# Moving the self products and the key-weight products of a graph and attention layer to the start of its second gather

**Trace summary.** One profiled execution on the slowest core, in us unless ns is written; L12 is line 12 of the kernel. 1 busy time (PEld: TensorE's weight loads), 2 busy tenths in 40 slices (PEclk: granted clock), 3 DMA queues, 4 the chain that ended last, 5 costly groups with the idle time before them and its releaser, 6 DMA issues.

```text
span 2163.9 us, 34254 instructions
## 1 busy us (share of the span) xinstructions
PE 2032.2 (94%) x12526; PEld 1899.5 (88%) x12526; DVE 1293.5 (60%) x2391; ACT 701.2 (32%) x1011; POOL 954.1 (44%) x893
## 2 busy tenths in 40 slices
PE   6898997776799999999999999999999999999997
PEld 5776675345699999999999999999999999999995
DVE  5884665655455656655556565555565655556565
ACT  2111332432233333333333333333333333333342
POOL 2443444760244544444445444444454444444434
PEclk9999998575899999999999999999999999999999
DMA  4445665861121121111111211121112111211121
GB/s 149 156 169 177 235 241 179 270 190 51 48 82 63 63 85 77 66 62 70 73 62 62 91 71 66 62 78 65 62 62 98 66 64 62 81 62 62 44 87 44
DMA packets 52072, 208.66 MB, mean 96 GB/s; under 512 B 6284, under 2 KB 10412, under 8 KB 36914
## 3 DMA queue, kind: packets, MB, share of 16 engines
q1 hardware_dynamic: 38738, 164.42, 21.0%
q0 software_dynamic: 13280, 43.53, 6.5%
HBM read 184.83 MB, written 23.09 MB: 96 GB/s over the span
## 4 chain that ended last, share of the span: by engine, by line
PE 81%; DVE 6%; DMA 4%; issue 4%; POOL 3%; ACT 2%; SPq 0%; DVEq 0%; POOLq 0%; ACTq 0%
PE ps L1179 23%; PE ps L1181 23%; PE ps L1180 23%; PE ps L1374 5%; DMA msg<-h_table,row_i 3%; PE ps L1427 3%; POOL tile_val L499 2%; PE ps L1244 1%; ACT wr_h L590 1%; DVE msg_l L776 1%; PE ps L1245 1%; DVE wr_l L776 1%; DMA wr_raw<-in_w_rel_t 1%; ACT msg_h L590 0%; DVE ht_l L776 0%
## 5 line engine op out<-in xcount | busy, mean ns | idle before, releaser
L1179 PE MATMUL ps<-z_h,w_h 128*128 128x314 f32 x2048 | 641.2, 313 | 3.8 <-DVE acc L1036 3.8
L1181 PE MATMUL ps<-z_h,w_l 128*128 128x314 f32 x2048 | 630.1, 308 | 0.0
L1180 PE MATMUL ps<-z_l,w_h 128*128 128x314 f32 x2048 | 627.6, 306 | 0.0
L525 POOL TENSOR_TENSOR w_l<-w_raw,w_h 128x512 fp32r<-128x512 f32 x256 | 335.0, 1336 | 224.2 <-ACT w_h L590 219.9
L1179 PEld LDWEIGHTS ps<-z_h,w_h 128*128 128x128 f32 x2048 | 386.5, 189 | 5.8 <-DVE acc L1036 3.9
L1180 PEld LDWEIGHTS ps<-z_l,w_h 128*128 128x128 f32 x2048 | 387.4, 189 | 0.2
L1181 PEld LDWEIGHTS ps<-z_h,w_l 128*128 128x128 f32 x2048 | 385.8, 188 | 0.0
L552 POOL TENSOR_TENSOR prob<-prob,srec 125x400 f32<-125x400 f32 x160 | 136.6, 853 | 486.8 <-DVE srec L1059 486.8
L1036 DVE TENSOR_TENSOR acc<-acc,ps 128x314 f32<-128x314 f32 x512 | 239.3, 478 | 124.6 <-PE ps L1181 124.5
L685 ACT ACTIVATE prob<-prob 125x400 f32<-125x400 f32 x160 | 86.0, 538 | 528.3 <-DVE prob L1055 528.3
L569 POOL TENSOR_TENSOR zacc<-zacc,zsq 128x628 f32<-128x628 f32 x128 | 197.4, 1542 | 134.7 <-ACT zsq L710 134.7
(11 more groups left out here) (225 smaller groups left out, 3435.9 us busy)
## 6 DMA issues: line engine op xcount, KB each, us to landing
w_raw<-in_wz_w SPq DMA_DIRECT2D x64, 1024.0 KB, 4.8
wq_raw<-in_wq_t SPq DMA_DIRECT2D x32, 1024.0 KB, 6.7
h_table<-hout SPq DMA_DIRECT2D x80, 250.0 KB
wr_raw<-in_w_rel_t SPq DMA_DIRECT2D x17, 1024.0 KB, 9.0
brow<-bqk_rows SPq DMA_DIRECT2D x32, 195.3 KB
wkv<-in_w_kv SPq DMA_DIRECT2D x4, 1024.0 KB
brel<-in_b_rel SPq DMA_DIRECT2D x16, 250.0 KB
msg<-h_table,row_i POOLq DMA_INDIRECT x166, 5.4
```

The source lines that it names most:

```text
L525: pool.tensor_tensor(w1_l[f][:, h, :], w1_raw[:, h, :], w1_h[f][:, h, :].bitcast(F32), ALU.subtract).then_inc(S["w1_lo"], 1)
L1179: pe.matmul(dst, lh, rh, start=start, stop=False)
L1180: pe.matmul(dst, lh, rl, start=False, stop=False)
L1181: return pe.matmul(dst, ll, rh, start=False, stop=stop)
```

**Old kernel.**

- median of 3 runs: 2164.55 us (2162.84 to 2166.67)
- the profiled execution: 2165.67 us, span 2163.9 us
- TensorE busy: 2032.2 us (94%), mean granted clock 0.957
- VectorE, ScalarE, GpSimd busy: 60%, 32%, 44%
- 400 to 425 us: TensorE busy, granted clock: 16.84 of 25 us, 0.57
- 650 to 700 us: TensorE busy, granted clock: 50.00 of 50 us, 1.00

**Task.**

```python
N, E, D, R = 625, 10000, 512, 8
xn = layernorm(x)
h_self = xn @ W_self.T + b_self
H_all = einsum('rod,nd->rno', W_rel, xn) + b_rel[:, None, :]     # 16 tables of 625 x 512
msg_to_heads = H_all[rel, tails]
msg_to_tails = H_all[rel + R, heads]
agg = segment_sum(msg_to_heads, heads, N) + segment_sum(msg_to_tails, tails, N)
x = x + relu(h_self + agg)
# then a feed-forward block: k, v = rms(x) @ Wkv_w; w = silu(k @ aw1_w + aw1_b) @ aw2_w ... ; 32 units of attention and a wide MLP
```

**Modification.**

1. The self products leave the place between tables 7 and 8 and come last, after table 15. The bias row of the self part opens the five accumulation banks at block 44 (`self_bias`), and the first gather's 83 tiles are spread evenly over blocks 44 to 79 instead of two a block from block 41 and five at the end.
2. The key-weight products come right after the self products, before the first tile of the second gather.
3. Loads: the key weights (2 MB) get their own place, in space that the first query and MLP weights use later, and are loaded during table 4. The 4 MB of `wkv` and the 2 MB of `wq_raw0` and `w1_raw` are loaded when 8 tiles of the second gather are left; before, the key weights and `wkv` were loaded in pieces during the second gather, and the other two during tables 3 and 5.
4. Block numbers are loaded into registers 8 tiles at a time in the first gather too.
5. Waits: GpSimd starts a step of the sort on `tile_hot` alone, and TensorE waits for `lane_hot` itself; the gather no longer waits for `msg_hi`, only for `msg_lo`, which comes after it.

```diff
+    raw_at = whole.at
     wq_raw0 = whole.put("wq_raw0", [128, HU, D])
     w1_raw = whole.put("w1_raw", [128, HU, FH])
+    wkt = Shelf(raw_at).put("wkt", [128, G, D])
...
-    TABLES = tuple(range(R)) + (R2,) + tuple(range(R, R2))
-    SELF = R
-    TILES_AT = [8 * NB + 1 + t // 2 if t < 2 * (8 * NB - 1) else 2 * R * NB - 1 for t in range(MD)]
-    KEYS_AT = MD + MD // 2
+    FIRST_AT = R * NB + 4
+    TILES_AT = [FIRST_AT + t * (R2 * NB - FIRST_AT) // MD for t in range(MD)]
+    RL = 8
...
-            if j == 3:
-                sp.dma_start(wq_raw0[...], wq_t[0]).then_inc(wq_in[0], 16)
-            if j == 5:
-                sp.dma_start(w1_raw[...], wz_w1[0, 0]).then_inc(S["w1_in"], 16)
+            if j == 4:
+                sp.dma_start(wkt[:, :, :], wk_t).then_inc(S["lm_in"], 16)
...
         sp.wait_ge(S["table_mm"], NB * (R2 + 1))
-        for g in range(G):
-            sp.wait_ge(S["seg_mm"], MD + 2 * (g + 1))
-            sp.dma_start(wkt[:, g, :], wk_t[:, g, :]).then_inc(S["lm_in"], 16)
+        sp.wait_ge(S["a1_mm"], 1)
+        sp.wait_ge(S["seg_mm"], 2 * MD - MR)
         for kb in range(KB):
-            sp.wait_ge(S["seg_mm"], MD + 2 * G + 8 * (kb + 1))
             sp.dma_start(wkv[:, kb, :], w_kv[:, kb, :]).then_inc(S["kv_in"], 16)
+        sp.dma_start(wq_raw0[...], wq_t[0]).then_inc(wq_in[0], 16)
+        sp.dma_start(w1_raw[...], wz_w1[0, 0]).then_inc(S["w1_in"], 16)
...
-            pool.wait_ge(S["hots_ready"], 2 * (q + 1))
+            pool.wait_ge(S["hots_ready"], 2 * q + 1)
...
-                    pool.wait_ge(S["msg_hi"], t + 1 - MR)
                     pool.wait_ge(S["msg_lo"], t + 1 - MR)
...
-            if i == SELF:
+            if i == R:
                 unpack(1)
-                continue
-            for n in range(NB * table_no(i), NB * (table_no(i) + 1)):
+            for n in range(NB * i, NB * (i + 1)):
...
         def sort(q):
+            pe.wait_ge(S["hots_ready"], 2 * q + 2)
...
+        def self_bias():
+            pe.wait_ge(S["unpacked"], 2)
+            pe.wait_ge(S["bself_hi"], 1)
+            for b in range(NB):
+                pe.matmul(ps[0:RB, b, :], ones_r[:, :], bself_h[:, :], start=True, stop=False)
...
         def segments(ts):
-            if ts:
-                blocks = tile_blocks(ts[0] // MD, ts[0] % MD, len(ts))
-                for t, block_of in zip(ts, blocks):
-                    segment(t, block_of)
+            for t in ts:
+                d, n = t // MD, t % MD
+                if n % RL == 0:
+                    block_regs[d] = tile_blocks(d, n, min(RL, MD - n))
+                segment(t, block_regs[d][n % RL])
...
-            if i == SELF:
-                pe.wait_ge(S["unpacked"], 2)
+            if i == R2:
                 for b in range(NB):
                     block_mm(i, b, ps[0:RB, b, :], False).then_inc(S["table_mm"], 1)
-                ...
                 continue
...
+                if n == FIRST_AT:
+                    self_bias()
                 segments(ts)
-        for n in range(0, MD, MR):
-            segments([MD + m for m in range(n, min(n + MR, MD))])
-            if n <= KEYS_AT - MD < n + MR:
-                keys_weights()
+        keys_weights()
+        segments(range(MD, 2 * MD))
```

More of the change, by code:

```diff
@@ L99, in build_layer @@
     colc = whole.put("colc", [128, C_END])
+    raw_at = whole.at
     wq_raw0 = whole.put("wq_raw0", [128, HU, D])
     w1_raw = whole.put("w1_raw", [128, HU, FH])
+    wkt = Shelf(raw_at).put("wkt", [128, G, D])
+    assert whole.at - raw_at == 4 * G * D
     kf = whole.put("kf", [128, G, L])
@@ L139, in build_layer @@
     wkv = late.put("wkv", [128, KB, 2 * G * DK])
-    wkt = late.put("wkt", [128, G, D])
     assert late.at <= graph.at
@@ L274, in spread @@
         return ap.unsqueeze(len(shape) - 1).to_broadcast(shape)
-    TABLES = tuple(range(R)) + (R2,) + tuple(range(R, R2))
-    SELF = R
-    def table_no(i):
-        return i if i < SELF else i - 1
     SORT_AT = [2 * NB + 1 + q * (6 * NB - 1) // SQ for q in range(SQ)]
-    TILES_AT = [8 * NB + 1 + t // 2 if t < 2 * (8 * NB - 1) else 2 * R * NB - 1 for t in range(MD)]
-    KEYS_AT = MD + MD // 2
+    FIRST_AT = R * NB + 4
+    TILES_AT = [FIRST_AT + t * (R2 * NB - FIRST_AT) // MD for t in range(MD)]
+    RL = 8
     def over_units(eng, step):
@@ L341, in next_wr @@
                 sp.wait_ge(S["wr_lo"], i + 1)
-                load_wr(TABLES[i + 2], i % 2)
+                load_wr(i + 2, i % 2)
         next_wr(0)
-        for i in range(R2 + 1):
-            if i == SELF:
-                next_wr(i + 1)
-                continue
-            j = table_no(i)
+        for j in range(R2):
             for b in range(NB):
                 if b == 3:
-                    next_wr(i + 1)
+                    next_wr(j + 1)
                 sp.wait_ge(S["hout_ready"], NB * j + b + 1)
@@ L358, in _ @@
                 load_brel(j + 2, j % 2)
-            if j == 3:
-                sp.dma_start(wq_raw0[:, :, :].rearrange("p h d -> p (h d)"), wq_t[0]).then_inc(wq_in[0], 16)
-            if j == 5:
-                sp.dma_start(w1_raw[:, :, :].rearrange("p h d -> p (h d)"), wz_w1[0, 0]).then_inc(S["w1_in"], 16)
+            if j == 4:
+                sp.dma_start(wkt[:, :, :], wk_t).then_inc(S["lm_in"], 16)
             if j == 6:
@@ L369, in _ @@
         sp.wait_ge(S["table_mm"], NB * (R2 + 1))
-        for g in range(G):
-            sp.wait_ge(S["seg_mm"], MD + 2 * (g + 1))
-            sp.dma_start(wkt[:, g, :], wk_t[:, g, :]).then_inc(S["lm_in"], 16)
+        sp.wait_ge(S["a1_mm"], 1)
+        sp.wait_ge(S["seg_mm"], 2 * MD - MR)
         for kb in range(KB):
-            sp.wait_ge(S["seg_mm"], MD + 2 * G + 8 * (kb + 1))
             sp.dma_start(wkv[:, kb, :], w_kv[:, kb, :]).then_inc(S["kv_in"], 16)
+        sp.dma_start(wq_raw0[:, :, :].rearrange("p h d -> p (h d)"), wq_t[0]).then_inc(wq_in[0], 16)
+        sp.dma_start(w1_raw[:, :, :].rearrange("p h d -> p (h d)"), wz_w1[0, 0]).then_inc(S["w1_in"], 16)
         sp.wait_ge(S["agg_mm"], NB)
@@ L633, in _ @@
             for t in range(MD):
-                if i > SELF and TILES_AT[t] // NB == table_no(i):
+                if TILES_AT[t] // NB == i:
                     split_msg(t)
         for t in range(MD, 2 * MD):
+            if t == MD + MR:
+                hi_a1()
             split_msg(t)
-            if t == KEYS_AT + MR:
-                hi_a1()
         act.wait_ge(S["ln_var"], 2)
@@ L810, in drain @@
                 dve.wait_ge(brel_in[k], 16 * (j // 2 + 1))
-            dve.wait_ge(S["table_mm"], n + 1 if j < SELF else n + 1 + NB)
+            dve.wait_ge(S["table_mm"], n + 1)
             if j >= 2:
@@ L894, in _ @@
             drain(n)
-        for i in range(2, R2 + 1):
+        for i in range(2, R2):
             split_wr(i + 1)
-            if i == SELF:
+            if i == R:
                 unpack(1)
-                continue
-            for n in range(NB * table_no(i), NB * (table_no(i) + 1)):
+            for n in range(NB * i, NB * (i + 1)):
                 for q in range(SQ):
@@ L918, in _ @@
         for t in range(MD, 2 * MD):
+            if t == MD + MR:
+                lo_a1()
             split_msg(t)
-            if t == KEYS_AT + MR:
-                lo_a1()
         for b in range(NB):
@@ L1224, in sort, with block_mm @@
             mm.then_inc(S["sort_mm"], 1)
-        def block_mm(i, b, dst, last):
+        def block_mm(i, b, dst, alone):
             cut = slice(b * RB, (b + 1) * RB)
@@ L1229, in block_mm @@
                 mm = three(dst, xn_h[:, kb, cut], xn_l[:, kb, cut], wr_h[:, i % 2, kb, :], wr_l[:, i % 2, kb, :],
-                           kb == 0, kb == KB - 1 and last)
+                           kb == 0 and alone, kb == KB - 1 and alone)
             return mm
+        def self_bias():
[3 more added lines that the diff above has]
+                pe.matmul(ps[0:RB, b, :], ones_r[:, :], bself_h[:, :], start=True, stop=False)
         def tile_blocks(d, n, count):
@@ L1245, in segment @@
             pe.matmul(dst, hot[:, k, 0:RB], msg_l[:, k, :], start=False, stop=False).then_inc(S["seg_mm"], 1)
+        block_regs = {}
         def segments(ts):
-            if ts:
-                blocks = tile_blocks(ts[0] // MD, ts[0] % MD, len(ts))
-                for t, block_of in zip(ts, blocks):
-                    segment(t, block_of)
+            for t in ts:
[3 more added lines that the diff above has]
+                segment(t, block_regs[d][n % RL])
         def keys_weights():
-            pe.wait_ge(S["lm_in"], 16 * (4 + G))
+            pe.wait_ge(S["lm_in"], 16 * 5)
             pe.wait_ge(S["cols_in"], 16)
@@ L1269, in _ @@
             pe.wait_ge(S["wr_lo"], i + 1)
-            if i == SELF:
-                pe.wait_ge(S["unpacked"], 2)
+            if i == R2:
                 for b in range(NB):
                     block_mm(i, b, ps[0:RB, b, :], False).then_inc(S["table_mm"], 1)
-                pe.wait_ge(S["bself_lo"], 1)
```

(13 more changed lines are left out.)

**Effect.** The edit saved 0.95% of the run time.

| | before | after |
|---|---|---|
| median | 2164.55 us | 2143.57 us (5 runs, 2139.41 to 2149.43) |
| ratio to before | | 0.9905, 95% interval 0.9886 to 0.9925 |
| profiled execution, span | 2165.67, 2163.9 us | 2141.84, 2140.1 us |
| TensorE busy, mean granted clock | 2032.2 us, 0.957 | 2027.1 us, 0.962 |

The kernel is 21 us (1%) faster; 39 us were forecast, and 2113 to 2141 us as the range.

What follows compares the result with a forecast made beforehand. The prediction took TensorE as the bound up to table 15, then GpSimd's issue of the second gather. 23 us (earlier last store) + 17 (shorter gather) - 1 (crowding) = 39 us, giving 2125 us, between 2113 and 2141.

Steps and rivals of the forecast that it cites:

- what bounds the stages: Touched part: TensorE bounds up to table 15, then the second gather, which GpSimd issues one tile after another.
- where the moved products hide: Second gather's head: 14 us self and about 10 us key products fit 24 us; 16 buffered tiles keep GpSimd going.
- the sort: Sort before the tables: TensorE waited only 5.2 us for GpSimd, so GpSimd's earlier start gives perhaps 3 us.
- the last store 23 us earlier: Last table store, at 362.66 us: moves about 23 us forward through self products, unpacking wait and sort.
- 104 us of issue: Second gather: GpSimd's issue takes 104 us of about 117 us from last store to last tile, 17 us less.
- 1 us for the weight burst: End of second gather: weights first needed over 30 us after the last tile, so 1 us lost to crowding.
- its case for a slower end: Second gather: full ring stands during 24 us of products, 6 MB burst delays small transfers; about 2172 us, chance 0.02 slower.
- 4, 104, 6 and 2 us: Last store to last tile: 4 us store, 104 us issue, about 6 us last tile, 2 us friction; about 117 us.

**Why the change gained 21 us and not the 39 us forecast.**

**The cause of the gain.** Three blocks of TensorE time that stood in line no longer do. The 60 self products used to run between tables 7 and 8, where TensorE sets the pace: with 55 of them left out the kernel before went from 2164.3 to 2151.7 us (12.6 us; by the ratio 11.7, between 8 and 16), while leaving the same 55 out of the new kernel gave only 2.3 us (2143.6 to 2141.3). TensorE's wait of 6.4 us for the unpacking before them is gone: put back, it made the new kernel 5.4 us slower (2149.0). And the key products no longer stand in the middle of the second gather, where they stopped GpSimd for 6.65 us: put back there they cost 6.6 us (2150.2). The three sum to about 25 us by the medians (28 by the ratios); less the 2.3 us that the self products still cost in their new place it is 22 to 26. The measured gain is 21 us, since the same change also brought the sort's gain and the costs below.

**Right: what bounds the stages.** The forecast took TensorE as the bound up to the last table and GpSimd's issue of gathers after it. Both held. A gather was issued every 1.25 us at best, and weight traffic did not slow the issue: spreading 4 MB of weight loads over the second gather left it at 111.6 us, against 113.6 us with no weight load in it.

**Right: where the moved products hide.** It said that self and key products together fit into the time of the last store, the first gathers and 16 tiles of buffering. In the new kernel GpSimd does not stop once: it issued its first gather at 350.22 us, and TensorE ended the key products at 367.9 us with no wait of GpSimd over 0.3 us. What they cost GpSimd instead stands below under the 104 us.

**Right in size, only partly by its reason: the sort.** 3 us were forecast from GpSimd's earlier start; table 7 ended at 170.25 instead of 173.23 us. Only about 1 us of it is TensorE waiting less for GpSimd (9.4 us before and 8.3 us after, from 60 to 175 us). About 1.7 us is the clock: before, TensorE fell to 1.2 GHz from 130 to 134 us, behind a wait of 1.6 us (granted clock 0.91 from 116 to 135 us), and after it stayed at 1.00 there; that this comes from the change is not shown. GpSimd's waits fell by 15 us (43.0 us before, 27.9 after), but its multiplications took back 11 us of that: one takes 2.11 us when it starts just behind VectorE's second comparison, against 1.62 us when it starts ahead of a comparison. The Trainium skill, "SBUF — State Buffer", section "Who interferes with whom", says that a VectorE instruction with two inputs in SBUF contends with a GpSimd instruction that reads SBUF. The trace agrees in kind: the second comparison has two such inputs, and GpSimd's instruction became 0.49 us longer.

**Wrong: the last store 23 us earlier.** It came 17.3 us earlier. The lead was larger at first: the last product of table 8 ended at 184.46 instead of 214.17 us, 29.7 us ahead. The sizes are 14 us of products, 6.4 us of wait, about 2 us of half clock behind it, 3 us from the sort, 2.8 us for six tiles that ran before this point and now run behind it, and 1.4 us for the bias products (L1228), which also moved behind it. First the kernel before, then after:

```profile
213.94 0.39 PE L1181 MATMUL ps<-wr_h,xn_l 128*125 128x512 f32 x1
```

```profile
184.23 0.39 PE L1170 MATMUL ps<-wr_h,xn_l 128*125 128x512 f32 x1
184.55 1.41 PE L1228 MATMUL ps<-bself_h,ones_r 1*125 1x512 f32 x5
...
187.69 0.79 PE L1241 MATMUL ps<-msg_h,hot 128*125 128x512 f32 x1 [1.07 <-DVE hot L845]
```

The next seven tables gave 12.4 us back. ScalarE's weight splits, each started by the end of a table, show it; first the kernel before, then after (start of the split, its length):

```profile
299.31 1.93 ACT wr_h L590
...
320.13 1.93 ACT wr_h L590
```

```profile
276.65 1.93 ACT wr_h L580
...
299.49 1.93 ACT wr_h L580
...
323.13 1.93 ACT wr_h L580
```

Such a table took 20.8 us and takes 22.8 and 23.6 us now. The forecast had counted the products that leave the stretch and not the tiles that enter it. Between the end of table 8 and that of table 15 TensorE added 70 tiles before and adds 81 now: fewer tiles are left for the time behind the last table's last block (2 instead of 7), beside its drain and store, and for the time before the end of table 8. Eleven more tiles at 0.47 us are 5.2 us, and the bias products 1.4 us. The last drain gets 2.5 us back, as it starts 0.2 and not 2.7 us behind its block. The next part is the clock. Stretches of TensorE (busy, granted clock, share of the DMA engines, GB/s), before and then after:

```profile
279.00:300.00 21.00, 19.18 (x83) 1.00 0.71 248
300.00:320.00 20.00, 18.26 (x78) 1.00 0.63 214
```

```profile
187.00:209.00 22.00, 21.24 (x84) 0.92 0.82 294
277.00:300.00 23.00, 21.27 (x85) 0.93 0.73 250
300.00:323.00 23.00, 21.20 (x83) 0.93 0.65 216
```

In most of these tables TensorE waits about 1.7 us for a tile behind the table's first block, in both kernels. In four of the seven tables after, it fell to 1.2 GHz for some 3 us behind such a wait, or in the one of 1.07 us before 187.69 us (products 0.43 instead of 0.23 us apart from 238.7 to 241.7 us); in the kernel before in one of seven. Each time costs about 1.5 us, so three more cost 4.6 us. The waits for tiles themselves are 11.9 instead of 10.2 us. That leaves about 2 us not assigned. How often the clock falls and how long the waits are differs from run to run (granted clock 0.94 to 0.96 from 170 to 345 us), and the last store came between 345.4 and 349.6 us in five traces of kernels that are the same up to there. The trace of the new kernel has the earliest of them, so that its 17.3 us is, if anything, a lucky reading.

**Wrong: 104 us of issue.** The forecast took 104 us, which is 83 gathers at the undisturbed 1.25 us. It also read it as 92.1 us busy and 12.2 us of issue in the kernel before, but the profile puts only a part of the regular gaps down to "issue": 82 gaps of 0.30 us are 24.6 us, and of the 14.9 us read as lost behind ScalarE only one stop of 6.65 us was more than such a gap. The gathers of the new kernel took 109.5 us from first to last, and what was missed is how long GpSimd needs for one of them. From the timeline of the new kernel:

```profile
376.44 0.69 DVE L766 TENSOR_TENSOR msg_l<-msg,msg_h 128x512 fp32r<-128x512 f32 x1
376.66 1.29 POOL L507 DMA_INDIRECT msg<-h_table,row_i  x1 [0.30 <-DVE msg_l L766]
...
426.67 0.94 POOL L507 DMA_INDIRECT msg<-h_table,row_i  x1 [0.30 <-DVE msg_l L766]
427.27 0.69 DVE L766 TENSOR_TENSOR msg_l<-msg,msg_h 128x512 fp32r<-128x512 f32 x1 [0.62 <-ACT msg_h L580]
```

The first gather began while VectorE's subtraction (`msg_l`, two inputs in SBUF) was running and ended 0.82 us after it; the second began before the subtraction and took its usual 0.94 us. This holds throughout. In the second gather of all eight traces, one of each kernel, 244 of 664 gathers began behind the start of a subtraction that still had over 0.12 us to run, and every one ended 0.81 to 0.84 us after that subtraction, at up to 1.47 us; of the other 420 one took 1.66 us and the rest 0.94 to 1.04 us. VectorE's short comparison `hot` is not the reason, as in two of the 244 no `hot` ran beside the gather (one took 1.43 us), and one gather that began beside a subtraction with one input in PSUM (`a_l`) and had `hot` in its middle took 0.94 us. No run changed this alone, so it rests on the traces.

What these meetings add to 102.8 us accounts for each stretch: 6.6 us in the new kernel (109.5 us), 2.0 us with the self products left out (104.9), 10.9 us with the loads behind the last tile (113.6), 8.6 us with the weights spread (111.6), and 13.3 us in the kernel before, plus its stop (122.2). In the new kernel they begin in a row when VectorE catches up behind the key products (370 us) and go on for 28 us, though from 376 to 400 us VectorE was busy for only 14.2 of 24 us: once a gather and a subtraction fall together, they can stay so for twenty turns. With the self products left out, and so less to catch up, there was no such row. How long it lasts varies: in the run with the loads behind the last tile it was 53 us, before anything differed between the two kernels.

**Wrong: 1 us for the weight burst.** The forecast asked when the weights are needed (over 30 us later, which was right); that they collide with the small transfers stood only in its case for a slower end, and its sum priced it at 1 us. The 6 MB are requested while the last 8 tiles are in flight. From the last gather to the next layer's first addition it took 8.0 us before and 15.6 us after: the last gather alone took 12.04 us. In every run that kept the burst there, that tail was 14.6 to 15.6 us; in the one that moved the requests behind the last tile it was 7.9 us, and in the one that spread 4 MB over the gather and moved the rest behind it 8.0 us. So it costs about 7 us at that point. By the times those two runs gained 4 us (2139.6 and 2139.9 us), with intervals that overlap that of the new kernel; their gathers were issued over 113.6 and 111.6 us because more of them met a subtraction, which the moved requests did not cause in the first of the two.

**The sum.** Last store 17.3 us earlier, 12.7 us less from first to last gather, 7.6 us more for the tail: 22.4 us, against 39. Of the 17 us missing, 6 are the tables, 5 the issue and 6 to 7 the burst. (The forecast's own terms for the time behind the last store, 4, 104, 6 and 2 us, add up to 116 and not to its 117 us; that is nothing beside the misses.)

**What to carry to other kernels.**

Work taken off a bound engine is worth what it took there only if nothing is moved into its place: count the items of each stage before and after, not just those that the change is about. A load that is needed late must still be started where no small transfer that others wait for is in flight; here it should wait for the last small gather. Buffers do hide a block of work in front of a paced producer, but only where they are empty, at the head of the stream; the same 10 us in its middle cost 6.6 us. And two engines can lengthen each other's instructions by nothing but the moment at which they start, so a stretch paced by one of them has a length that no count of its instructions gives.

**What the runs showed of the hardware beyond that.**

- An indirect gather of 128 rows of 2 KB costs GpSimd 0.95 us with 0.30 us to the next. If a VectorE subtraction of 128 x 512 elements with two inputs in SBUF is already running, the gather ends 0.81 to 0.84 us after the subtraction (244 gathers, up to 1.47 us); a subtraction that starts inside the gather leaves it at 0.94 to 1.04 us, but for one gather of 1.66 us.
- The same gather takes 3.5 to 3.8 us to land beside other gathers (up to 6.7 us in the kernel before, with weights loading beside it), and 11.0 to 12.0 us when 6 MB of plain loads (over 400 GB/s) are requested just before it.
- A GpSimd multiplication of 125 x 840 elements takes 1.62 us when it starts ahead of VectorE's comparison, and the comparison is then the longer one (1.60 us for 125 x 420 elements); it takes 2.11 us when it starts just behind a comparison with two inputs in SBUF.
